# Full-height matmuls for the prologue's maxima and the last units of a causal attention, with zero-padded keys

### What does this kernel compute?

```python
x = hidden_states                                # (2, 1024, 128) float32
x = x + 0.5 * ffn(layernorm(x))                  # shared expert + top 2 of 7 routed experts
x = x + attn(layernorm(x))                       # 16 heads of 8, causal
x = x + 0.5 * ffn(layernorm(x))

def attn(x):                                     # b = 2, s = 1024, E = 128, H = 16, D = 8
    v = (x @ w_v + v_b).reshape(b, s, H, D).transpose(0, 2, 1, 3)
    q = (x @ w_q + q_b) @ w_k.T + k_b
    qh = q.reshape(b, s, H, D).transpose(0, 2, 1, 3)
    kh = x.reshape(b, s, H, D).transpose(0, 2, 1, 3)
    scores = jnp.einsum('bhqd,bhkd->bhqk', qh, kh) / D ** 0.5
    scores = jnp.where(causal, scores, finfo.min)
    out = jnp.einsum('bhqk,bhkd->bhqd', softmax(scores), v)
    return out.transpose(0, 2, 1, 3).reshape(b, s, E) @ c_proj_w + c_proj_b
```

### Which lines change?

In the prologue, and in the last two bodies behind the last maximum (`u` in the orders), the matmuls of maxima and units take all 128 rows of the queries or keys. So that the other three heads add nothing, two of the three key buffers become four blocks, one per head, of which block j holds only rows of head j and is zero elsewhere; the third has the same shape and is not zeroed, since no full-height matmul reads it. The zeros are written once by GpSimd during the first expert layer, in place of memsets on an idle buffer that spaced its scatters there. Each group's keys are now loaded by four DMAs, one per head, and the first of them waits for all the zeros. A diagonal maximum of the prologue is now followed by one 128-column mask matmul where four 32-column ones went ahead of it. The loop bodies' maxima and units keep 32 rows. `probs_narrow` moves in SBUF.

```diff
--- before.py
+++ after.py
@@ -235,7 +235,7 @@
 
 
 
-ORDERS = ['KKRUURKaKKURRUURaKKKURRURUaaKKRURURKKRURUaKKUURRKKURURKKUURRRURaRUUURRRRURRUaRURRUUaURRUaUURRaRURURUKaKURRUKKRRUUKKaURRU', 'KKRUURKaKKURRUURaKKKURRURUaaKKRURURKKRURUaKKUURRKKURURKKUURRUaUUURRRUUaUEUUaUEUaUUaUUEUaUUUEUaUU', 'RUUaUUEUaUUEUEaaUUUUEaUUUUUUUEaUUURUUaUUUaUaaEaaW']
+ORDERS = ['KKRUURKaKKURRUURaKKKURRURUaaKKRURURKKRURUaKKUURRKKURURKKUURRRURaRUUURRRRURRUaRURRUUaURRUaUURRaRURURUKaKURRUKKRRUUKKaURRU', 'KKRUURKaKKURRUURaKKKURRURUaaKKRURURKKRURUaKKUURRKKURURKKUURRuauuuRRRuuauEuuauEuauuauuEuauuuEuauu', 'RuuauuEuauuEuEaauuuuEauuuuuuuEauuuRuuauuuauaaEaaW']
 RINGN = len(RINGS[LOOP])
 RING0 = [len(RING_PROLOGUE), len(RING_PROLOGUE), len(RING_PROLOGUE) + len(RINGS[LAST_BUT_ONE]) - RINGN]
 RING_END = RING0[LAST] + RINGN * (GROUPS - 1) + len(RINGS[LAST])
@@ -382,14 +382,12 @@
             with ExitStack() as s3:
 
 
-                K.keys = [None, sb("keys1", [P, SEQ], F32R, scope=s3), None]
-                K.probs_narrow = sb("probs_narrow", [P, len(NARROW), 4 * NARROW_WIDTH], scope=s3)
-                sb("gap4", [P, SEQ], scope=s3)
+                K.keys = [None, sb("keys1", [P, 4, SEQ], F32R, scope=s3), None]
                 with ExitStack() as s4:
-                    K.keys[0] = sb("keys0", [P, SEQ], F32R, scope=s4)
-                    sb("gap5", [P, 3 * SEQ], scope=s4)
+                    K.keys[0] = sb("keys0", [P, 4, SEQ], F32R, scope=s4)
                     with ExitStack() as s5:
-                        K.keys[2] = sb("keys2", [P, SEQ], F32R, scope=s5)
+                        K.keys[2] = sb("keys2", [P, 4, SEQ], F32R, scope=s5)
+                        K.probs_narrow = sb("probs_narrow", [P, len(NARROW), 4 * NARROW_WIDTH], scope=s5)
                     with ExitStack() as s5:
                         q_f0 = sb("q_f", [P, 2, CHUNK], scope=s5)
                         sb("gap2", [P, 2 * CHUNK], scope=s5)
@@ -460,7 +458,7 @@
     K.w_hi, K.w_lo = sem("w_hi"), sem("w_lo")
     K.sw_hi, K.sw_lo = sem("sw_hi"), sem("sw_lo")
     K.padded, K.blank, K.padded0 = sem("padded"), sem("blank"), sem("act_padded")
-    K.ranked = sem("ranked")
+    K.wiped, K.ranked = sem("wiped"), sem("ranked")
     K.NS = [{n: sem(f"n{k}_{n}") for n in
                   ("bn", "mv", "rstd", "z", "tr", "hi", "lo")} for k in range(3)]
     K.RS = {n: sem(f"r_{n}") for n in ROUTE_STEPS}
@@ -1234,8 +1232,10 @@
         if j == BATCHES[BATCH_OF[j]][0]:
             K.nc.gpsimd.wait_ge(K.FF[f]["ids"], 3 * BATCH_OF[j] + 3)
         scatter_pool(K, f, j)
-        if j < (WHOLE if f else WHOLE + 16):
+        if j < WHOLE:
             pause_pool(K)
+        elif f == 0 and j < WHOLE + 2 * WIPES:
+            wipe_pool(K, *divmod(j - WHOLE, WIPES))
         if f == 0 and j in FRONT_POOL:
             norm_rstd_pool(K, 1, FRONT_POOL[j])
 
@@ -1416,6 +1416,20 @@
     K.nc.gpsimd.memset(K.act[:, :, HID:], 0.0).then_inc(K.padded0, 1)
 
 
+WIPES = 8
+
+
+def wipe_pool(K, u, part):
+
+    e, n = K.nc.gpsimd, SEQ // 2
+    if (u, part) == (0, 0):
+        e.wait_ge(K.w_lo, len(WEIGHTS))
+        e.wait_ge(K.sw_lo, 5)
+        e.wait_ge(K.ld["const"], 16 * N_CONST_DMA)
+    j, half = divmod(part, 2)
+    e.memset(K.keys[u][:, j, half * n:(half + 1) * n].bitcast(F32), 0.0).then_inc(K.wiped, 1)
+
+
 def query_weights_pe(K):
 
     e = K.nc.tensor
@@ -1607,16 +1621,32 @@
     start = 0
     for i, k0, nb in parts:
         ins = K.nc.tensor.matmul(bank(K, r_bank)[:, start:start + nb * P], K.queries[u][head_rows(j), i * P:(i + 1) * P],
-                                 K.keys[u][head_rows(j), k0 * P:(k0 + nb) * P], start=not masked(n), stop=True,
+                                 K.keys[u][head_rows(j), j, k0 * P:(k0 + nb) * P], start=not masked(n), stop=True,
                                  skip_group_check=True)
         start += nb * P
     return ins
 
 
-def ring_pe(K, what, d, n, p, u, r, r_bank):
+def m_whole_pe(K, n, r_bank, u):
+
+
+    e, (parts, j) = K.nc.tensor, MAXES[n]
+    nb = parts[0][2]
+    dst = bank(K, r_bank)[:, 0:len(parts) * nb * P].rearrange("p (a k) -> p a k", k=nb * P)
+    for a, (i, k0, _) in enumerate(parts):
+        ins = e.matmul(dst[:, a, :], K.queries[u][:, i * P:(i + 1) * P], K.keys[u][:, j, k0 * P:(k0 + nb) * P],
+                       start=True, stop=True, skip_group_check=True)
+    if masked(n):
+        ins = e.matmul(dst[:, :, (nb - 1) * P:], K.mask_b[:, :],
+                       K.ident_b[:, :].unsqueeze(1).to_broadcast([P, len(parts), P]), start=False, stop=True,
+                       skip_group_check=True)
+    return ins
+
+
+def ring_pe(K, what, d, n, p, u, r, r_bank, whole=False):
 
     e, v = K.nc.tensor, (u + d) % 3
-    if r >= len(RING) and not (what == "max" and masked(n)):
+    if r >= len(RING) and (whole or not (what == "max" and masked(n))):
         e.wait_ge(K.A["taken"], r + 1 - len(RING))
     if r == RING_LAST:
         e.wait_ge(K.A["xup"], 1)
@@ -1624,8 +1654,8 @@
         e.wait_ge(K.NS[2]["lo"], 2)
     if what == "max":
         if n == 0:
-            e.wait_ge(K.ld_k[v], 32 * loads(p, u, d))
-        ins = m_unit_pe(K, n, r_bank, v)
+            e.wait_ge(K.ld_k[v], 80 * loads(p, u, d))
+        ins = (m_whole_pe if whole else m_unit_pe)(K, n, r_bank, v)
     elif what == "mrow":
         e.wait_ge(K.A["mm"], count(p, u, 1, d + 2))
         ins = e.transpose(bank(K, r_bank)[0:32, 0:P],
@@ -1637,11 +1667,11 @@
     ins.then_inc(K.A["ring"], 1)
 
 
-def unit_pe(K, p, u, d, n, start=False):
+def unit_pe(K, p, u, d, n, start=False, whole=False):
 
     e = K.nc.tensor
     w, j = UNITS[n]
-    v, at0 = (u + d) % 3, 0
+    v, at0, rows = (u + d) % 3, 0, slice(0, P) if whole else head_rows(j)
     if not start:
         e.wait_ge(K.A["ex"], count(p, u, NU, d * NU + n - 2))
     if n == 0:
@@ -1649,8 +1679,8 @@
     for product in STRIPS[w]:
         kt, half = PRODUCTS[product]
         q0, q1 = query_range(kt, half)
-        ins = e.matmul(slot(K, u, d, n)[:, at0:at0 + q1 - q0], K.keys[v][head_rows(j), kt * P:(kt + 1) * P],
-                       K.queries[v][head_rows(j), q0:q1], start=True, stop=True, skip_group_check=True)
+        ins = e.matmul(slot(K, u, d, n)[:, at0:at0 + q1 - q0], K.keys[v][rows, j, kt * P:(kt + 1) * P],
+                       K.queries[v][rows, q0:q1], start=True, stop=True, skip_group_check=True)
         at0 += q1 - q0
     ins.then_inc(K.A["sp"], 1)
 
@@ -1702,8 +1732,8 @@
     units = [(0, n) for n in range(AHEAD, NU)] + ([(1, n) for n in range(AHEAD)] if kind != LAST else [])
     masks = [k for k, (kind_of, _, n) in enumerate(ring) if kind_of == "max" and masked(n)]
     for what in ORDERS[kind]:
-        if what == "U":
-            unit_pe(K, p, u, *units.pop(0))
+        if what in "Uu":
+            unit_pe(K, p, u, *units.pop(0), whole=what == "u")
         elif what == "R":
             kind_of, dd, n = ring[took]
             assert took not in masks
@@ -1757,12 +1787,10 @@
             e.wait_ge(K.A["vev"], NCH)
             e.wait_ge(K.A["qf"], NCH)
         if r >= UNITS_FROM:
-            unit_pe(K, 0, 0, 0, r - UNITS_FROM, start=r - UNITS_FROM < 3)
-        if what == "max" and masked(n):
-            mask_pe(K, n, r, RING[r % len(RING)])
-        ring_pe(K, what, d, n, 0, 0, r, RING[r % len(RING)])
+            unit_pe(K, 0, 0, 0, r - UNITS_FROM, start=r - UNITS_FROM < 3, whole=True)
+        ring_pe(K, what, d, n, 0, 0, r, RING[r % len(RING)], whole=True)
     for n in range(len(RING_PROLOGUE) - UNITS_FROM, AHEAD):
-        unit_pe(K, 0, 0, 0, n, start=n < 3)
+        unit_pe(K, 0, 0, 0, n, start=n < 3, whole=True)
     for p in range(LOOP3):
         for u in range(3):
             pe_body(K, p, u, LOOP)
@@ -1962,17 +1990,18 @@
 def keys_load(K, p, u, d):
 
     v, row = (u + d) % 3, count(p, u, 4, 4 * d)
-    K.nc.sync.dma_start(K.keys[v][:, :].bitcast(F32), K.k_dram[at(row, 4)].rearrange("g r t -> (g r) t"))\
-     .then_inc(K.ld_k[v], 16)
-
-
-def rows_load(K, p, u, d, r):
+    for j in range(4):
+        K.nc.sync.dma_start(K.keys[v][32 * j:32 * j + 32, j, :].bitcast(F32),
+                            K.k_dram[at(row + j, 1)].rearrange("g r t -> (g r) t")).then_inc(K.ld_k[v], 16)
+
+
+def rows_load(K, p, u, d, numbers):
 
     e, v = K.nc.sync, (u + d) % 3
-    e.wait_ge(K.ld_k[v], 32 * loads(p, u, d))
+    e.wait_ge(K.ld_k[v], 80 * loads(p, u, d))
     alone(K, e)
     for part in range(2):
-        e.wait_ge(K.A["taken"], r + part + 1)
+        e.wait_ge(K.A["taken"], numbers[part] + 1)
         dst = K.queries[v][part:part + 97:32, :].bitcast(F32).rearrange("j (i q) -> j i q", q=P)
         src = K.m_rows[4 * KT * part:4 * KT * (part + 1), :].bitcast(F32)
         e.dma_start(dst, src).then_inc(K.ld_r[v], 16)
@@ -1982,7 +2011,7 @@
     if kind == LOOP:
         K.nc.sync.wait_ge(K.A["sp"], count(p, u, NU, 1))
         stack_load(K, p, u, 2)
-    rows_load(K, p, u, 1, count(p, u, RINGN, RING0[kind] + RINGS[kind].index(("mrow", 1, 0))))
```

(6 more changed lines are left out.)

### What did one profiled run look like?

One profiled execution on the slowest core, in us unless ns is written; L12 is line 12 of the kernel. 1 busy time (PEld: TensorE's weight loads), 2 busy tenths in 40 slices (PEclk: granted clock), 3 DMA queues, 4 the chain that ended last, 5 costly groups with the idle time before them and its releaser, 6 DMA issues.

```text
span 572.7 us, 12932 instructions
## 1 busy us (share of the span) xinstructions
PE 527.5 (92%) x4358; PEld 374.0 (65%) x4358; DVE 386.9 (68%) x1029; ACT 320.7 (56%) x694; POOL 269.8 (47%) x417
## 2 busy tenths in 40 slices
PE   5988879989999999999999999999899989899995
PEld 2888879988845654453444444345445889899994
DVE  4696635557396397989999999973453775445744
ACT  4553434448343247787777878777555434434643
POOL 8299887656583310304131111111308888854440
PEclk9899989999955558999999999979758999899998
DMA  8921424132761250405142231200001031431414
GB/s 280 291 70 48 113 75 126 43 103 85 229 181 46 74 186 2 175 2 174 28 149 79 99 137 39 102 2 2 2 0 34 30 90 43 123 90 41 130 39 116
DMA packets 40814, 52.65 MB, mean 92 GB/s; under 512 B 5616, under 2 KB 31728, under 8 KB 40112
## 3 DMA queue, kind: packets, MB, share of 16 engines
q1 hardware_dynamic: 31088, 39.03, 22.5%
q0 software_dynamic: 4480, 9.25, 4.9%
q10 hardware_dynamic: 5184, 3.55, 2.1%
HBM read 31.93 MB, written 28.00 MB: 105 GB/s over the span
## 4 chain that ended last, share of the span: by engine, by line
PE 51%; DVE 25%; issue 12%; DMA 5%; SPq 4%; POOL 2%; ACT 1%; DVEq 0%; ACTq 0%; POOLq 0%
DVE mxp L1785 19%; PE psum L1609 8%; PE psum L950 7%; PE psum L1693 6%; PE psum L1652 5%; PE psum L936 4%; PE psum L918 4%; PE psum L1599 3%; PE psum L916 3%; PE psum L917 3%; SPq L1275 2%; DMA wall_f<-in_ffn_sd 1%; DMA yc<-y_rows 1%; PE psum L1636 1%; POOL z_rows L1191 1%
## 5 line engine op out<-in xcount | busy, mean ns | idle before, releaser
L1785 DVE TENSOR_REDUCE mxp<-psum 128x1 f32<-128x512 f32 (+3 forms) x320 | 181.0, 630 | 32.3 <-PE psum L1609 32.2
L1841 ACT ACTIVATE probs<-psum 128x512 f32<-128x512 f32 x256 | 136.7, 600 | 45.1 <-PE psum L1652 44.1
L1609 PE MATMUL psum<-keys,queries 32*128 32x512 f32 (+3 forms) x384 | 107.7, 465 | 1.2 <-DVE mxp L1785 1.0
L1017 ACT ACTIVATE silu<-psum 128x352 f32<-128x352 f32 x107 | 49.6, 463 | 95.5 <-PE psum L918 70.2
L1652 PE MATMUL psum<-queries,keys 32*128 32x512 f32 (+3 forms) x384 | 99.7, 446 | 1.8 <-ACT probs L1841 1.8
L1214 POOL DMA_INDIRECT y_rows<-ys,to_row x76 | 74.2, 977 | 56.7 <-DVE ys L1096 30.7
L1060 DVE TENSOR_TENSOR act<-silu,psum 128x352 f32<-128x352 f32 x107 | 55.5, 519 | 65.1 <-ACT silu L1017 35.1
L950 PE MATMUL psum<-wall_f,at 128*128 (+1 forms) x648 | 92.1, 279 | 2.4 <-DVE x L1098 1.7
L1890 POOL TENSOR_SCALAR_AFFINE_SELECT probs<-probs 128x512 f32<-128x512 f32 x48 | 29.5, 635 | 131.6 <-ACT probs L1841 131.6
L950 PEld LDWEIGHTS psum<-wall_f,at 128*128 128x128 f32 x648 | 82.0, 194 | 3.8 <-issue 2.6
L1693 PE MATMUL psum<-probs,vg 128*32 128x512 f32 (+2 forms) x640 | 76.8, 555 | 0.0
(11 more groups left out here) (245 smaller groups left out, 798.3 us busy)
## 6 DMA issues: line engine op xcount, KB each, us to landing
z_rows<-q_stack SPq DMA_DIRECT2D x12, 682.5 KB, 5.8
keys<-k_stack SPq DMA_DIRECT2D x8, 512.0 KB, 6.3
queries<-q_stack SPq DMA_DIRECT2D x8, 512.0 KB, 5.1
zg_early<-z_rows SPq DMA_DIRECT2D x44, 65.0 KB
yc<-y_rows SPq DMA_DIRECT2D x10, 256.0 KB, 4.2
zg_late<-z_rows SPq DMA_DIRECT2D x32, 65.0 KB
yc<-y_rows ACTq DMA_DIRECT2D x6, 256.0 KB, 4.1
wall_f<-in_ffn_rd SPq DMA_DIRECT2D x1, 1344.0 KB, 16.8
```

Source lines behind the costliest of these rows:

```text
L1609: ins = K.nc.tensor.matmul(bank(K, r_bank)[:, start:start + nb * P], K.queries[u][head_rows(j), i * P:(i + 1) * P], K.keys[u][head_rows(j) ...
L1785: e.tensor_reduce(dst, scores, AX.X, ALU.max).then_inc(K.A["taken"], 1)
L1841: e.activation(strip_of(K, w)[:, j, :], slot(K, u, d, n)[:, 0:strip_width(w)], ACT.Exp, scale=SCALE).then_inc(K.A["ex"], 1)
```

### What were the times without the change?

| what | value |
|---|---|
| median of 3 runs | 572.92 us (568.94 to 573.08) |
| profiled execution, its own time | 574.49 us |
| its span | 572.7 us |
| mean granted TensorE clock | 0.908 of full speed |
| PE busy | 527.5 us (92%) |
| VectorE (DVE) busy | 386.9 us (68%) |
| ScalarE (ACT) busy | 320.7 us (56%) |
| GpSimd (POOL) busy | 269.8 us (47%) |
| first and last matmul of the maxima start at | 157.5 and 386.6 us |

### Did it help?

Faster: a run takes 3.9% less time than it did.

The kernel after takes 550.76 us (median of 4 runs, 543.39 to 550.87) where the kernel before takes 571.51 us in 4 runs: the ratio is 0.961, 95% interval 0.952 to 0.970. The profiled execution took 550.85 us (span 549.1), and its mean granted clock is 0.955 where it was 0.908. That is faster, as forecast, but by 20.8 us instead of some 10, and outside the range.

What follows compares the result with a forecast made beforehand. It took TensorE at half clock to bound the kernel where the change acts. Prologue 9, plus 2 behind the last maximum, minus 1 for key loads, gave 10 us: 562.5 us, with 8 chances in 10 for 554 to 571.

Steps and rivals of the forecast that it cites:

- the 16 unmasked maxima ahead of the first mask: Start of the prologue: already paced by VectorE at 0.59 us each, so they gain nothing.
- The prologue gives 9 us: Prologue: masked maxima give 8 us, projections between them about 4 us; with the clock high for three quarters, 9 us.
- the price of a masked maximum: Prologue: one of 512 columns gains 0.25 us, one of 384 about 0.3; some 30 give 8 us.
- three quarters: Prologue: the share of it for which the clock was taken to be high, giving 9 us.
- 2 us behind the last maximum: Behind the last maximum: a higher clock gives about 5 us, lost overlap of units takes back about 3.
- 5 us for the clock: Behind the last maximum, where the clock is mixed (1.00 and 0.50): a higher clock gives about 5 us.
- 3 us back for pairs of units that no longer overlap: Behind the last maximum: pairs of units that overlapped on separate rows run one after another, taking back about 3 us.
- The split key loads cost 1 us: Ahead of the first maximum: split key loads hold the queries' load back, 1 us more.
- The zeros, in the place of other memsets: Zeros of the key blocks: they replace other memsets and cost nothing.

### Why the forecast had the right sign and half the size

**The main cause.** The time fell because, in the prologue (the matmuls from 157 us to the first pv matmul, ahead of the loop) and behind the last maximum, the maxima (score matmuls that VectorE reduces to row maxima) and the units (score matmuls that ScalarE takes exp of) use 128 array rows instead of 32. With every other part of the change kept and only the rows put back to 32, the kernel took as long as before (ratio 1.0006, 0.995 to 1.006); with 128 rows the ratio is 0.961. Full height in the prologue alone gives 0.971, behind the last maximum alone 0.988, and the two add up. As forecast, the 16 unmasked maxima ahead of the first mask gained nothing (from the start of the first to that of the last 7.9 us before, 7.8 us after), since VectorE paced them.

**"The prologue gives 9 us": too small; it gave 13.8 us (58.0 to 44.2).** The step that failed is the price of a masked maximum, a diagonal block of scores with the mask matmul beside it. It was taken to be all clock, 0.25 to 0.3 us, and cut by a quarter for the time at half clock. But a masked maximum became faster at half clock too: one of 384 columns came every 0.84 us before and every 0.56 us after, at the same granted clock of 0.50. Before, the mask covered four strips of 32 columns and the maximum 32 rows; after, both cover the whole array, and the next weights load along with the mask's. The full-height maximum with the old masks still took 0.85 us, and the 32-row maximum with the new mask 0.84 us: either change alone saves nothing at half clock, and only both together do. In us of the prologue, 128 rows with the old masks gave 9.4 (58.0 to 48.6), and the new mask on top 4.4 (48.6 to 44.2) at nearly the same mean clock; the new mask with 32 rows gave 1.4. So what was forecast from the clock alone, 9 us, is close to the 9.4 measured with the old masks, in part by luck, as the clock was high for 58% of that prologue and not for three quarters; the shape is the term that the sum lacked. VectorE's reductions, at 0.69 us for 512 columns, are the floor under both effects: on the chain of work that ended last they held 1.1% of the time from 160 to 200 us before, 17.8% with 128 rows and the old masks, and 55.4% after. Without masks 32 rows took 47.7 us and 128 rows 43.3 us. The Trainium skill (TensorE: Matmul & The Clock Gate, "The mechanism") says that a weight load is pulled ahead of matmuls in flight when it targets a row group that doesn't conflict, or the background weight buffer. For the full-height pair the trace agrees: the load starts with the mask matmul, at 167.76 us, while the maximum ahead of it still runs. Between two shapes it came 0.22 us behind the start of the mask.

**"2 us behind the last maximum": too small; it gave 7.4 us (50.0 to 42.6).** With full height there and 32 rows in the prologue, the gain against 32 rows everywhere was 1.3%, 7 us. Two terms made up the forecast: 5 us for the clock and 3 us back for pairs of units that no longer overlap. Both were mis-sized, the second above all: it is not to be seen in the time. Five matmuls of units that took 0.75 us together now take 1.02 us, yet the stretch from the last maximum to the first projection matmul, at full clock in both, took 10.9 us before and 10.8 us after. There the shape gives back what the overlap costs. Four full-array transposes between units, from their start to that of the next unit, took 0.58 us before and take 0.36 us after. Start, us, engine and line, before and then after:

```profile
388.29 0.75 PE L1652 MATMUL psum<-queries,keys 32*128 32x512 f32 x5
...
391.69 0.66 PE L2036 MATMUL psum<-ident,ao_f 128*128 128x128 f32 x4
392.27 0.38 PE L1652 MATMUL psum<-queries,keys 32*128 32x256 f32 x2
```

```profile
375.23 1.02 PE L1682 MATMUL psum<-queries,keys 128*128 128x512 f32 x5
...
378.58 0.60 PE L2064 MATMUL psum<-ident,ao_f 128*128 128x128 f32 x4
378.94 0.48 PE L1682 MATMUL psum<-queries,keys 128*128 128x256 f32 x2
```

The rest of the stretch gave 7.3 us: from 400 to 435 us the clock was 0.66 before, and 1.00 in the answering stretch after, and from the first projection matmul to the last pv the time went from 39.1 to 31.8 us. With 32 rows the stretch from the last maximum took 48.9 to 55.7 us in three traces, at a mean clock of 0.83 to 0.66, and with full height 42.6 to 44.7 us in five, at 1.00 to 0.92; so the 7.4 us depend on the execution before that was profiled.

**"The split key loads cost 1 us": wrong.** The first maximum started at 157.1 us, before at 157.5. Its start comes right behind the value projections' last matmul, in both kernels. The zeros, in the place of other memsets, cost nothing to be seen there, as forecast.

**What is not the change.** The profiled executions differ by 23.6 us, the medians by 20.8. The last 133 us were 3.1 us shorter after, but as short (133.2 us) with 32 rows everywhere; before, a stretch of the second expert layer (490 to 500 us) ran at 0.83. The loop, where nothing changed but where the keys lie, took 171.1 us before, 172.2 after with two dips of the clock (at 275 to 285 and 330 to 340 us) and 167.6 in a run without one, the one with 128 rows and four masks; so a dip costs some 2 us. The same kernel took 543.39 us in one run, at a mean clock of 0.982, and 550.87 in another, at 0.955; such dips would fit, but only one of its executions was traced. What sets them off was not found.

### What carries over to other kernels?

If a stretch of 32-row matmuls shows TensorE busy all the time at a granted clock of 0.50, try the same matmuls with zero-padded operands over all rows: a single matmul took no longer (0.69 us against 0.68 for 384 columns at half clock), and the kernel gained 3.9%. What it costs is the overlap of neighbours on separate rows (0.75 to 1.02 us for five units). Look at the shapes of neighbouring matmuls too, since alternating between tile shapes cost some 0.23 to 0.28 us a pair, while masks of the same shape as the scores cost the prologue about 1 us in all (44.2 against 43.3 us). Price a slower engine stage by what the next engine allows: VectorE's 0.69 us a reduction, and not TensorE's 0.36 us, was the floor.

### What did the runs show that was not expected?

- Changing the tile shape between two matmuls costs about as much at full clock (0.59 us against 0.36 us for a mask and a maximum of 512 columns) as at half (0.84 us against 0.56 us for one of 384).
- Taking the masks out of a prologue of 32-row maxima saved 9 us (56.6 to 47.7 us); out of a full-height one, less than 1 us (44.2 to 43.3 us).
- In the kernel before, value projections over the full array, 24 matmuls in 2.8 us ahead of the first maximum, run at full clock; as many again, 12 at a time between 32-row maxima at 189 and 194 us, did not bring the clock back (0.50 from 189 to 196 us).
- With a full-height prologue the clock still falls when VectorE sets the pace: TensorE was busy 4.12 of 5 us from 160 to 165 us, and the clock fell at 165 us.
